# A decoder layer on one core: the order of an iteration's work on three engines

### What is the reference?

```python
x = x + attn(layernorm(x), Wq, bq, Wk, bk, Wv, bv, Wo, bo)     # 16 heads share one key/value head; the query is v itself
x = x + xattn(layernorm(x), ctx, pos, pos, Wq, Wkv, Wout, bout) # 32 heads of 8, axial rotation of queries and keys
x = x + ffn(layernorm(x), gate_w, expert_up_w, expert_down_w, shared_up_w, shared_down_w)

# ffn: softmax over 16 experts, the best 2 of 4 groups by their maxima, then the best 4 experts in those groups
scores = softmax(xt @ gate_w.T);  gidx = top_k(scores.reshape(T, 4, 4).max(-1), 2)
masked = where(group of expert in gidx, scores, 0);  w, eidx = top_k(masked, 4);  w = w / w.sum()
out = sum over e of cw[:, e] * (swiglu(xt @ up[e].T) @ down[e].T) + swiglu(xt @ shared_up.T) @ shared_down.T
```

### What does the change do?

ScalarE computes the exponential of the gate (`exp_gate`) ahead of the queries' copy, and copies the turned queries ahead of the self-attention copy; the turned keys' copy moves behind the self-attention exponentials. TensorE does the second half of the weighted sum (`av(1)`) and the query projection ahead of the shared gate, and turns the rotated queries between the shared gate and the shared lift. VectorE, in iterations with a tile d, alternates the group selection of d, the turn and division of c and the rotation of b (`best_and_rotated`); the reciprocal of the self-attention sums comes behind the rotation, the division and turn back of c ahead of the shared product, and the count moves to the slots. `best_groups`, `weighted_sum` and `rope` are only split into functions of one step each.

```diff
@@ -661,9 +661,10 @@
                 a, b, c, d = n, n - 1, n - 2, n - 3
                 if live(2):
                     probabilities(c, 1)
+                if live(3):
+                    exp_gate(d)
                 if live(1):
                     queries_in(b)
-                    rotated_keys(b)
                 if live(0):
                     for h in range(2):
                         r = slice(SEQ * h, SEQ * h + SEQ)
@@ -674,8 +675,8 @@
                                 act.wait_ge(S["p1Tp_done"], a)
                         act.activation(p1[r, r], B5[r, r], ACT.Exp, bias=nmx1[r, :], scale=ASCALE,
                                        accum_out=sum1[r, :]).then_inc(S["p1_done"], 1)
-                if live(3):
-                    exp_gate(d)
+                if live(1):
+                    rotated_keys(b)
                 if n < 3:
                     rsqrt(0, n + 1)
                 if n == 2:
@@ -683,14 +684,14 @@
                 if early(n) is not None:
                     act.preload_act_table_set("silu_and_others")
                     shared_silu(early(n))
+                if live(1):
+                    rotated_queries(b)
                 if first(a):
                     act.wait_ge(S["fold_step"], 3)
                     act.activation(wu_s[:].rearrange("p c n -> p (c n)"), SB[0][:], ACT.Copy).then_inc(S["fold_step"], 1)
                 if live(0):
                     act.wait_ge(S["p1Tp_done"], a + 1)
                     act.activation(p1T[:], B5[:, 0:P], ACT.Copy).then_inc(S["p1T_ev"], 1)
-                if live(1):
-                    rotated_queries(b)
                 if early(n) is not None:
                     act.preload_act_table_set("natural_log_exp_and_others")
                 if first(a):
...
@@ -1022,33 +1102,28 @@
                     gate_shift(d)
                 if live(4):
                     slots(n - 4)
+                if live(4):
+                    count(n - 4)
                 if n < 3:
                     stats_of(((1,), (), range(12, T))[n])
-                if live(0):
-                    dve.wait_ge(S["p1_done"], 2 * a + 2)
-                    if not first(a):
-                        dve.wait_ge(S["x1_done"], a)
-                    dve.reciprocal(rsum1[:], sum1[:]).then_inc(S["rsum1_done"], 1)
                 if live(3):
-                    best_groups(d, 0, n + 1 if more(n) else None)
-                elif more(n):
+                    best_and_rotated(n, a, b, c, d)
+                else:
+                    if live(1):
+                        dve.wait_ge(S["q_done"], b + 1)
+                        for part in rope(B6, qr, qs, b, "qs_done"):
+                            part()
+                        queries_sum(b)
+                    exponential_sum(a)
                     ln_step1(0, n + 1)
                     ln_step2(0, n + 1)
                     ln_step3(0, n + 1)
                     ln_step4(0, n + 1, xn1, "xn1_done")
                     if n == 2:
                         ln_rest()
-                if live(4):
-                    count(n - 4)
-                if live(1):
-                    dve.wait_ge(S["q_done"], b + 1)
-                    rope(B6, qr, qs, b, "qs_done")
-                    dve.wait_ge(S["qs_done"], b + 1)
-                    dve.tensor_tensor(qs[:], qr[:], qs[:], op=ALU.add).then_inc(S["qsum_done"], 1)
+                        weighted_sum(c)
                 if early(n) is not None:
                     shared_product(early(n))
-                if live(2):
-                    weighted_sum(c)
                 if first(a):
                     dve.wait_ge(S["fold_step"], 3)
...
+            def queries_sum(b):
+
+                dve.wait_ge(S["qs_done"], b + 1)
+                dve.tensor_tensor(qs[:], qr[:], qs[:], op=ALU.add).then_inc(S["qsum_done"], 1)
+
+            def best_and_rotated(n, a, b, c, d):
+
+                cosine, odd, even = rope(B6, qr, qs, b, "qs_done")
+                if more(n):
+                    normalised(0, n + 1)
+                group_maxima(d)
+                best_two(d)
+                turned_sum(c)
+                best_places(d)
+                sum_reciprocal(c)
+                places_float(d)
+                dve.wait_ge(S["q_done"], b + 1)
+                cosine()
+                groups_hot(d)
+                odd()
+                groups_mask(d)
+                even()
+                masked(d)
+                queries_sum(b)
+                exponential_sum(a)
+                divided(c)
+                turned_back(c)
...
@@ -1446,26 +1533,25 @@
                     if live(3) and not first(d):
                         pe.wait_ge(S["slotE_done"], d)
                     rotated_keys(b)
+                if live(2):
+                    pe.wait_ge(S["prob_done"], 2 * c + 2)
+                    av(1).then_inc(S["av_done"], 1)
+                if live(1):
+                    pe.wait_ge(S["xn2T_ev"], b + 1)
+                    queries()
                 if early(n) is not None:
                     if first(early(n)):
                         pe.wait_ge(S["sw_in"], 32)
                     pe.wait_ge(S["prob_done"], 2 * c + 1)
                     shared_gate(early(n))
                 if live(1):
-                    pe.wait_ge(S["xn2T_ev"], b + 1)
-                    queries()
+                    rotated_queries(b)
                 if early(n) is not None:
                     shared_lift(early(n))
                 if live(0):
                     pe.wait_ge(S["p1_done"], 2 * a + 2)
                     pe.wait_ge(S["mx1_done"], 2 * a + 2)
                     pe.transpose(B5[:, 0:P], p1[:], ident[:]).then_inc(S["p1Tp_done"], 1)
-                if live(2):
-                    pe.wait_ge(S["prob_done"], 2 * c + 2)
-                    av(1).then_inc(S["av_done"], 1)
-                if live(1):
-                    rotated_queries(b)
-                if live(0):
                     if first(a):
                         pe.wait_ge(S["fold_step"], 4)
                         next_u(0)
```

More of the change, by code:

```diff
@@ L853, in normalised, with group_maxima, best_two, best_places @@
                 ln_step4(k, t, (xn1, xn2, xn3)[k], ("xn1_done", "xn2_done", "xn3_done")[k])
-            def best_groups(d, k=0, t=None):
+            def group_maxima(d):
                 dve.wait_ge(S["lex_done"], d + 1)
                 dve.reduce_max(gmax[:, 0:GROUPS], lex[:].rearrange("p (g e) -> p g e", g=GROUPS), AX.X).then_inc(S["r_step"], 1)
-                if t is not None and k:
-                    ln_step1(k, t)
+            def best_two(d):
                 after(d, 1)
                 dve.max(gtop[:], gmax[:]).then_inc(S["r_step"], 1)
-                if t is not None and k:
-                    ln_step2(k, t)
+            def best_places(d):
                 after(d, 2)
                 dve.max_index(gidx[:], gtop[:], gmax[:]).then_inc(S["r_step"], 1)
-                if t is not None and k:
-                    ln_step3(k, t)
+            def places_float(d):
                 after(d, 3)
                 dve.tensor_copy(gidf[:], gidx[:, 0:TOPG]).then_inc(S["r_step"], 1)
-                if t is not None:
-                    normalised(k, t)
+            def groups_hot(d):
                 after(d, 4)
@@ L876, in best_groups, with groups_mask, masked @@
                                   iota[:, None, 0:GROUPS].to_broadcast([P, TOPG, GROUPS]), op=ALU.is_equal).then_inc(S["r_step"], 1)
+            def groups_mask(d):
                 after(d, 5)
                 dve.tensor_tensor(gm[:], ghot[:, 0, :], ghot[:, 1, :], op=ALU.add).then_inc(S["r_step"], 1)
+            def masked(d):
                 after(d, 6)
@@ L881, in best_groups @@
                                   gm[:, :, None].to_broadcast([P, GROUPS, E // GROUPS]), op=ALU.mult).then_inc(S["r_step"], 1)
+            def best_groups(d, k=0, t=None):
+                group_maxima(d)
+                if t is not None:
+                    ln_step1(k, t)
+                best_two(d)
+                if t is not None:
+                    ln_step2(k, t)
+                best_places(d)
+                if t is not None:
+                    ln_step3(k, t)
+                places_float(d)
+                if t is not None:
+                    normalised(k, t)
+                groups_hot(d)
+                groups_mask(d)
+                masked(d)
             def weigh_experts(d, c=None):
@@ L959, in positions, with turned_sum, sum_reciprocal, divided @@
                 dve.tensor_tensor(slotE[:], B7[:, 0:E], base_e[:], op=ALU.add).then_inc(S["slotE_done"], 1)
-            def weighted_sum(c):
+            def turned_sum(c):
                 dve.wait_ge(S["av_done"], c + 1)
                 dve.transpose(avT[:].rearrange("p b r -> p (b r)"), B4[:]).then_inc(S["avT_step"], 1)
+            def sum_reciprocal(c):
                 dve.wait_ge(S["avT_step"], 3 * c + 1)
```

(51 more changed lines are left out.)

### Where does the old version spend its time?

The page is one execution under the profiler, slowest core; times in us unless marked ns, Lnnn a source line. Parts: engine busy times, 40 slices in busy tenths (PEclk is TensorE's granted clock), DMA queues, the critical chain, the costliest instruction groups (busy, mean ns, idle before and its releaser), DMA issues. The chain is left out here.

```text
span 577.3 us, 15312 instructions
## 1 busy us (share of the span) xinstructions
PE 490.5 (85%) x4995; PEld 377.9 (65%) x4996; DVE 352.1 (61%) x1276; ACT 247.5 (43%) x700; POOL 271.9 (47%) x270
## 2 busy tenths in 40 slices
PE   0557879999999999999979668999999999999920
PEld 0436657777777777777857555777777777777710
DVE  2765898888988889888896862333333333333325
ACT  2224435665556655556544412343433434343400
POOL 1322125644456444464445351646666665666630
PEclk9997999999999999999988969999999999999975
DMA  7620221223312223122244123778777666666669
GB/s 227 194 97 7 66 68 58 88 77 96 105 58 89 84 90 105 59 88 87 86 140 141 40 79 79 127 142 154 132 119 115 111 109 102 110 107 110 90 140 335
DMA packets 56779, 62.22 MB, mean 108 GB/s; under 512 B 7664, under 2 KB 51088, under 8 KB 56720
## 3 DMA queue, kind: packets, MB, share of 16 engines
q1 hardware_dynamic: 39984, 39.95, 23.4%
q0 software_dynamic: 14448, 19.31, 20.4%
q10 hardware_dynamic: 2288, 2.18, 1.2%
HBM read 33.18 MB, written 28.23 MB: 106 GB/s over the span
## 5 line engine op out<-in xcount | busy, mean ns | idle before, releaser
L1639 PE MATMUL scores<-up_s,xn1T 128*128 x316 | 106.6, 460 | 0.7 <-ACT xn1T L742 0.7
L529 POOL DMA_INDIRECT acc<-yspace,xspace x40 | 62.5, 1562 | 50.8 <-DVE yspace L1224 33.5
L1648 PE MATMUL scores<-down_s,xn2T 88*128 x316 | 82.2, 382 | 0.6 <-ACT xn2T L750 0.6
L1219 DVE TENSOR_TENSOR xn<-xn,scores 128x176 f32<-128x176 f32 x79 | 26.6, 337 | 89.6 <-ACT xn L746 89.6
L529 POOL DMA_INDIRECT acc<-yspace,probT x39 | 60.7, 1557 | 37.9 <-DVE yspace L1224 21.6
L491 POOL TENSOR_TENSOR kr<-kr,ks 128x256 f32<-128x256 f32 x16 | 11.6, 723 | 114.6 <-DVE ks L1122 114.6
L1639 PEld LDWEIGHTS scores<-up_s,xn1T 128*128 128x128 f32 x316 | 53.7, 190 | 17.7 <-issue 0.9
L1648 PEld LDWEIGHTS scores<-down_s,xn2T 88*128 88x128 f32 x316 | 53.7, 190 | 6.2 <-issue 0.8
L750 ACT ACTIVATE xn2T<-scores 88x256 f32<-88x256 f32 x79 | 29.9, 379 | 56.8 <-PE scores L1655 56.8
L746 ACT ACTIVATE xn<-scores 128x176 f32<-128x176 f32 x79 | 25.0, 317 | 64.7 <-PE scores L1639 64.7
L1342 PE MATMUL scores<-xn3T_all,sup_s 128*128 128x128 f32 x360 | 48.4, 288 | 2.7 <-POOL xn3T_all L461 2.7
(11 more groups left out here) (234 smaller groups left out, 1041.9 us busy)
## 6 DMA issues: line engine op xcount, KB each, us to landing
up_s<-in_upw SPq DMA_DIRECT2D x16, 352.0 KB
xspace<-routed SPq DMA_DIRECT2D x40, 136.5 KB
probT<-routed SPq DMA_DIRECT2D x39, 136.5 KB, 2.5
acc<-zeros SPq DMA_DIRECT2D x34, 128.0 KB, 3.0
down_s<-in_downw SPq DMA_DIRECT2D x16, 176.0 KB
routed<-pad SPq DMA_DIRECT2D x17, 136.5 KB, 3.2
xn3T_all<-acc SPq DMA_DIRECT2D x4, 512.0 KB, 6.4
out<-xres SPq DMA_DIRECT2D x4, 512.0 KB, 4.2
```

What stands on the lines that cost most here:

```text
L529: pool.indirect_dma_start(acc[k % 2], bass.IndirectOffsetOnAxis(ap=xg[k][:, D:D + 1].bitcast(I32), axis=0), y[k], None, compute_op=ALU.add ...
L1219: dve.tensor_tensor(act_, sil, SB[0][:, INTER:2 * INTER], op=ALU.mult).then_inc(S["a_done"], 1)
L1639: last = pe.matmul(SB[0][:, 0:2 * INTER], xgT[:, h * P:h * P + P], up_s[:, bass.ds(e, 1), h, :].rearrange("p a n -> p (a n)"), start=h == ...
L1648: last = pe.matmul(SB[1 + 2 * (k % 2)][:, 0:D], aT[:, h, :], down_s[:, bass.ds(e, 1), h, :].rearrange("p a n -> p (a n)"), start=h == 0, s ...
```

### What were the times without the change?

| what | us |
|---|---|
| time, median of 3 (578.97 to 580.36) | 578.97 |
| the profiled execution's own time | 579.09 |
| its span in the trace | 577.3 |
| one iteration: turned queries on TensorE start at 201.01, then at 218.97 | 17.96 |
| stretch 113.00 to 213.50, busy: TensorE / VectorE / ScalarE / GpSimd | 94.44 / 88.92 / 57.40 / 48.37 |
| stretch 340.00 to 577.00 (routed experts), busy TensorE | 208.62 |

### Did it help?

Change in run time: +5.4%.

| | before | after |
|---|---|---|
| time, median (lowest to highest), us | 578.97 (578.80 to 580.36) | 610.73 (610.25 to 611.27) |
| span of the profiled execution, us | 577.3 | 608.9 |
| first maxima of iteration 3 to those of iteration 15, us | 214.99 | 246.36 |
| one iteration with the shared block in that stretch, us | 17.95 | 19.81 at full TensorE clock; 21.2 to 22.8 where the clock fell |
| granted TensorE clock in that stretch | 1.00 | 0.94 |

The change makes the kernel slower: the ratio is 1.0543, 95% interval 1.0525 to 1.0562, or 31.8 us. The 12 iterations from the first maxima of iteration 3 to those of iteration 15 take 246.36 - 214.99 = 31.4 us longer, so the loss sits there; the ends of the kernel matter little. Eleven of these iterations have the shared block; iteration 3 has the selection but no shared block.

A forecast was written before the change was run, and what follows sets the result against it. The prediction took VectorE's instruction list to bound each iteration: about +4.5 us over 12 iterations with the shared block, about 1.5 us gained in the one without, +3 us in sum, hence 582 us, between 572 and 588.

The forecast's parts named there:

- VectorE's waits for the self-attention exponentials and for the gate's: On VectorE in each iteration: waits of 1.4 us and 0.17 us, together 1.57 us, both filled by the change.
- selection, turn and rotation follow without a gap: On VectorE: the gate's exponential and second weighted sum come earlier, so these steps run on and small dependent steps hide.
- the queries' sum was put 1.1 us earlier: On VectorE: the sum of the queries starts near 217.4 us instead of 218.49.
- The lift behind the turn delays the scores and the down projection: On TensorE: the 1.50 us lift follows the turned queries; the second half starts 0.3 to 0.5 us later per iteration.
- the prediction's 220.5: On TensorE: forecast start of the scores, in us on the timeline before the change, where they started at 219.88.
- The one iteration with selection and no shared block gains 1.5 us: In the single iteration that selects groups but has no shared block: about 1.5 us saved.
- The strongest way to the other side: TensorE has hidden room, the lift drains sooner, half of 1.57 us stays gained in 12 iterations: about 569 us.

### Why was the prediction right or wrong?

The prediction was 582 us, from 572 to 588, slower likelier than faster. The direction was right, the size far off: 610.73 us.

**The main cause of the loss** is a cast on VectorE that stands still until an instruction of GpSimd ends; the lift's new place behind the turned queries makes the delay cost more. The new order on ScalarE copies the turned keys behind the self-attention exponentials, so that GpSimd's masked copy of the keys (1.89 us) starts 0.27 us ahead of the cast in the group selection; the cast takes 1.65 us where it took 0.25. With that masked copy cut to 16 of its 1024 elements per partition, which leaves most of the keys those of the first tile, and nothing else touched, the cast took 0.10 us, an iteration 18.30 in place of 19.81 us, and the kernel 582.34 us: of the 31.8 us, 28.4 are gone. With the keys' copy alone put back ahead of the exponentials, and all work done, the cast ended with GpSimd again, 0.84 us earlier in the iteration, an iteration took 18.97 us and the kernel 593.52 us. With the lift alone put back ahead of the turn the cast still took 1.64 us and the kernel 589.89 us.

Step by step:

- *VectorE's waits for the self-attention exponentials and for the gate's (1.57 us an iteration) are filled by the new order.* Right: both are gone from the trace. But half of what was to follow, "selection, turn and rotation follow without a gap", was wrong. **This is the step that failed:** the queries' sum was put 1.1 us earlier than before; it came 0.08 us later, 6.29 us after the iteration's first maxima against 6.21. No term of the sum was for GpSimd. Before the change the cast took 0.25 us because the masked copy was about to end (216.65 us, the cast 216.43 to 216.68); the change starts the cast 0.56 us earlier in the iteration and the copy 0.84 us later, and the cast's 1.65 us take up the whole gain. With the cast freed the sum came 4.77 us after the first maxima.
- *The lift behind the turn delays the scores and the down projection, 0.3 to 0.5 us an iteration.* Right, and well sized for a sum that comes early: with the stall taken away the iteration took 18.30 us against 17.95, 0.35 more, and the scores started 8.13 us after the first maxima where the prediction's 220.5 amounts to 8.2. That the kernel then took 582.34 us against 582 forecast is in part chance, as the next step shows. With the late sum the same order costs more, since nothing on TensorE fills the time until the sum: with the lift alone put back ahead of the turn an iteration took 18.65 us in place of 19.81.
- *The one iteration with selection and no shared block gains 1.5 us.* Wrong: it took 19.78 us against 17.39. The cast stood still there too (1.65 us), and the granted clock was 0.83 in it where it had been 1.00. With the masked copy cut short it still took 18.53 us at a clock of 0.82; with the lift put back as well, a step that this iteration doesn't have, it took 16.67 us at full clock.
- *TensorE's clock was not in the sum at all.* It was at full speed in the loop before. In the changed kernel TensorE stands idle 1.87 us in each iteration ahead of the turn, and in five of the eleven iterations with the shared block its granted clock falls behind that wait to the lower level; four of them take 21.2 to 21.3 us and one 22.78 in place of 19.8. With three useless products in that wait the clock held, and the 12 iterations took 8.9 us less; the whole kernel took 2.7 us less, 608.06, as parts outside the loop took longer for a reason that stays open.
- *The strongest way to the other side was that VectorE's gain stays, near 569 us.* With both delays removed (the masked copy cut short and the lift ahead of the turn) the kernel took 576.02 us, a ratio of 0.9943 (0.9910 to 0.9976), and an iteration 17.90 against 17.95 us: in the loop there is next to no gain to keep. The reading of that timeline, which no run tests, is that TensorE's list sets the pace: it reaches the scores 7.74 us after the first maxima, against 7.60 before.

The sum as measured, over the 12 iterations: 11 x 1.86 = 20.5 us at full clock in those with the shared block, 2.4 us in the one without (its lower clock included), and about 8.5 us, the rest of 31.4, that goes with the clock (8.9 by the run with the wait filled). How the 1.86 us split depends on which delay is taken away first, since the two overlap: the stall gives back 1.51 us alone and 0.75 once the lift is back in its place, the lift's place 1.15 alone and 0.40 once the stall is gone. The clock's part hangs on TensorE's wait, which takes both: with the cast short the wait was 0.35 us, with the lift ahead 0.54, and the clock held in both.

The Trainium skill, "SBUF — State Buffer", section "SBUF: two separate sides", states that VectorE in its two-port modes and GpSimd share one pair of ports under a lock held for a whole instruction, and that the second to come waits for all of it. The traces here agree: GpSimd's copy came 0.27 us ahead of the cast, and the cast ended 0.03 us behind it. In which mode the cast ran no trace shows. The profile before had a sign of it, as the next part but one shows.

### What carries over to other kernels?

When a change moves an instruction of VectorE or of GpSimd, put the two engines' lists beside each other at their new times: a tiny VectorE instruction can inherit nearly the whole length of a GpSimd one (here 1.65 of 1.89 us). An instruction whose rows show two durations at the same shape may have such a partner, and its row is then no price for another place. An earlier step is worth what the engine behind it can use: here the lift stood between the queries and the scores on TensorE, and a longer idle time on TensorE was paid for a second time in its clock. Two delays that overlap do not add: take each away alone, and then both.

### What did the runs show of the hardware?

The collision was visible before the change, in an instruction that nobody moved. From the timeline before, the normalisation of the cross attention beside GpSimd's sum of the keys, and the same operation without such a neighbour:

```profile
155.25 0.41 DVE L793 TENSOR_SCALAR xn<-xres,mv,rstd 128x256 f32<-128x256 f32 x1
157.21 0.72 POOL L491 TENSOR_TENSOR kr<-kr,ks 128x256 f32<-128x256 f32 x1 [6.43 <-DVE ks L1122]
157.28 0.80 DVE L793 TENSOR_SCALAR xn<-xres,mv,rstd 128x256 f32<-128x256 f32 x1
```

The same shape takes 0.41 us alone and 0.80 us beside GpSimd. Not every VectorE operation waits: before the change the maxima of the groups, which started inside the masked copy (215.75 us, the copy 214.76 to 216.65), took 0.17 us, and 0.16 us in the changed kernel with no copy beside them; there the reciprocal that starts at the same time as the masked copy, 193.53 us, took 0.35 us, as before. A sum of two SBUF tensors does wait. In iteration 1 of the changed kernel:

```profile
35.11 1.89 POOL L502 TENSOR_TENSOR kblk<-kT,hmask 128x1024 f32<-128x1024 f32 x1 [2.60 <-ACT kT L646]
...
35.93 1.35 DVE L1031 TENSOR_TENSOR qs<-qr,qs 128x256 f32<-128x256 f32 x1
```

It took 1.35 us in place of 0.42 and ended 0.28 us behind GpSimd's copy; in the run with the keys' copy put back, where the masked copy was over by the time of this sum, it took 0.42 us. The section "Who interferes with whom" of the same page of the Trainium skill ("SBUF — State Buffer") says so of VectorE instructions with two inputs in SBUF against GpSimd instructions that read it, and that an instruction with one SBUF input outside the two-port modes does not; the sum above agrees, and so do the maxima and the reciprocal, as far as traces that don't show the mode can tell.
